# A sequence mixer with expert routing: four passes with 128 chunks of 8 positions each, in place of two passes with chunks of 16

## The diff under test

Chunks have 8 positions and a pass takes one sequence, so that there are four passes of two groups each in place of two passes of four. Each pass has 8 state steps and 7 carry steps, and R, the rows that apply the carried state, has 8 blocks in place of 16. The first carry power is A^8. u has buffers for two passes. States of passes 1 to 3 are copied by ScalarE, as are six of the eight transposed inputs. The products that did no work (`idle_products`) are no longer called. The carries of pass h + 1 stand inside the routing of the second group of pass h, and the early table of tiles stands by itself between groups 5 and 6. The diff, cut to its core:

```diff
--- before.py
+++ after.py
@@ -14,9 +14,10 @@
 P = 128
 RSQRT_MAGIC = 0x5F3759DF
-R_CHAIN = [(0, None, 0, 1), (0, 0, 1, 1), (1, 0, 2, 2), (2, 0, 4, 4), (3, 0, 8, 4), (3, 4, 12, 4)]
-CARRY_STEPS = 6
+R_CHAIN = [(0, None, 0, 1), (0, 0, 1, 1), (1, 0, 2, 2), (2, 0, 4, 4)]
+CARRY_STEPS = 7
+CARRY_POWER = 3
...
-    L = 16
+    L = 8
     CH = T // L
-    HALF = NSEQ * T // (P * L)
+    PASSES = NSEQ * T // (P * L)
     TPG = 4
     GW = TPG * P
     QUADS = L // TPG
-    GROUPS = HALF * QUADS
-    SEQS = NSEQ // HALF
+    GROUPS = PASSES * QUADS
+    SEQS = NSEQ // PASSES
+    HALVES = 2
+    HG = GROUPS // HALVES
+    SPAN = P // E
+    SPANS = GROUPS * TPG // SPAN
...
-    xv = x.rearrange("b t d -> (b t) d").rearrange("(h p l) d -> p h l d", h=HALF, p=P)
-    ov = out.rearrange("b t d -> (b t) d").rearrange("(h p l) d -> p h l d", h=HALF, p=P)
+    xv = x.rearrange("b t d -> (b t) d").rearrange("(h p l) d -> p h l d", h=PASSES, p=P)
...
+                if g >= 2 * QUADS:
+                    pe.wait_ge(z1_ready, QUADS)
...
                 pe.wait_ge(ends_ready[h], n + 1)
-                if h >= 1 and n == 0:
-                    pe.wait_ge(state_ready[h], L - 1)
+                if h == 1 and n == 0:
+                    pe.wait_ge(dest_ready, TOP)
+                elif h == 2 and n == 0:
+                    pe.wait_ge(activated, 2 * GROUPS)
                 mm(ps_carry[h][:, 0:SEQS * (CH - d)].rearrange("p (b c) -> p b c", b=SEQS),
-                   pq[:, 4 + n, 1, :], ends[h][:, :, 1:CH + 1 - d], start=True, stop=True).then_inc(carry_product[h], 1)
+                   pq[:, CARRY_POWER + n, 1, :], ends[h][:, :, 1:CH + 1 - d], start=True, stop=True).then_inc(carry_product[h], 1)
...
+                if g == 1:
+                    pe.wait_ge(ends_ready[1], CARRY_STEPS + 1)
...
@@ -592,111 +611,102 @@
             transpose_x(2)
             square(2)
             state_step(0, 1)
+            square(3)
             state_step(0, 2)
-            gates(2)
+            transpose_x(3)
             state_step(0, 3)
-            square(3)
+            square(4)
             state_step(0, 4)
-            transpose_x(3)
+            square(5)
             state_step(0, 5)
...
             pe.wait_ge(centre_ready, 1)
             pe.wait_ge(gate_in, 16)
...
+            mm(ps_r[:, 0:E], centre[:], gate_sb[:], start=True, stop=True).then_inc(gate_centred, 1)
+            state_step(0, 6)
+            square(6)
+            state_step(0, 7)
+            square(7)
             rows_of_R(0)
...
+            pe.wait_ge(zeros_ready, PASSES)
             carry_step(0, 0)
-            transpose_x(7)
+            gate_u(2)
             carry_step(0, 1)
             square(8)
+            rows_of_R(1)
             carry_step(0, 2)
+            gate_g(2)
+            carry_step(0, 3)
             square(9)
-            carry_step(0, 3)
+            rows_of_R(2)
+            carry_step(0, 4)
+            rows_of_R(3)
+            carry_step(0, 5)
             mixer_out_local(0)
-            carry_step(0, 4)
-            carry_step(0, 5)
+            carry_step(0, 6)
+            gate_u(3)
             pe.wait_ge(route_consts_ready, 7)
             mixer_out_carry(0)
-            rows_of_R(3)
+            gate_g(3)
             tokens(0)
...
             input_step(1, 0)
             input_step(1, 1)
-            mixer_out(2)
             state_step(1, 1)
             state_step(1, 2)
-            gates(6)
-            tokens(2)
+            mixer_out_local(1)
             state_step(1, 3)
-            ranks(1)
+            mixer_out_carry(1)
             state_step(1, 4)
-            mixer_out(3)
             state_step(1, 5)
+            ranks(0)
             state_step(1, 6)
-            gates(7)
-            tokens(3)
             state_step(1, 7)
...
+            tokens(1)
             for n in range(CARRY_STEPS):
                 carry_step(1, n)
...
+                if n % 2 == 0:
+                    transpose_x(4 + n // 2)
+            ranks(1)
+            mixer_out(2)
+            gates(4)
+            tokens(2)
+            gates(5)
+            input_step(2, 0)
+            input_step(2, 1)
+            mixer_out(3)
+            for s in range(1, 4):
+                state_step(2, s)
+            gates(6)
+            ranks(2)
+            tokens(3)
+            for s in range(4, L):
+                state_step(2, s)
+            gates(7)
+            for n in range(CARRY_STEPS):
+                carry_step(2, n)
+            ranks(3)
+            count_rows(HG)
+            for g in range(HG, GROUPS - 2, QUADS):
+                h = g // QUADS
+                mixer_out(g)
                 tokens(g)
+                input_step(h + 1, 0)
+                input_step(h + 1, 1)
                 mixer_out(g + 1)
+                for s in range(1, 4):
+                    state_step(h + 1, s)
                 ranks(g)
+                tokens(g + 1)
+                for s in range(4, L):
+                    state_step(h + 1, s)
+                for n in range(CARRY_STEPS):
+                    carry_step(h + 1, n)
+                ranks(g + 1)
+            mixer_out(GROUPS - 2)
+            tokens(GROUPS - 2)
+            mixer_out(GROUPS - 1)
+            ranks(GROUPS - 2)
             tokens(GROUPS - 1)
...
+            def copy_xT(g):
+                act.wait_ge(x_transposed, g + 1)
+                f(xT[g], ps_xt[:], ACT.Copy).then_inc(xT_ready, 1)
+            def copy_state(h, s):
+                act.wait_ge(state_product[h], s + 1)
+                if s == L - 1:
+                    act.wait_ge(zeros_ready, PASSES)
+                    f(ends[h][:, :, 1:CH + 1], ps_state[s % 2][:, 0:P].rearrange("p (b c) -> p b c", b=SEQS), ACT.Copy)\
+                        .then_inc(ends_ready[h], 1)
+                f(local[h][:, block_of(s)], ps_state[s % 2][:, 0:P], ACT.Copy).then_inc(state_ready[h], 1)
...
             copy_tokens(0)
-            copy_R(4)
+            for s in range(6):
+                copy_state(1, s)
+            normalise_tile(0, 0)
+            copy_state(1, 6)
+            normalise_tile(0, 1)
+            copy_state(1, 7)
+            normalise_tile(0, 2)
+            normalise_tile(0, 3)
+            copy_tokens(1)
+            second_payload(0)
+            for g in range(4, GROUPS):
+                copy_xT(g)
             gate_activations(4)
...
+            normalise_x1(1)
+            copy_tokens(2)
+            second_payload(1)
             gate_activations(5)
-            copy_state(1)
-            copy_state(2)
+            for s in range(4):
+                copy_state(2, s)
             gate_activations(6)
...
+            copy_tokens(3)
+            copy_state(2, 4)
+            copy_state(2, 5)
+            normalise_tile(2, 0)
+            copy_state(2, 6)
+            normalise_tile(2, 1)
+            copy_state(2, 7)
+            normalise_tile(2, 2)
+            normalise_tile(2, 3)
+            second_payload(2)
             gate_activations(7)
...
             normalise_x1(3)
             second_payload(3)
...
+            copy_tokens(4)
+            for s in range(4):
+                copy_state(3, s)
+            copy_tokens(5)
+            copy_state(3, 4)
+            copy_state(3, 5)
+            normalise_tile(4, 0)
+            copy_state(3, 6)
+            normalise_tile(4, 1)
+            copy_state(3, 7)
+            normalise_tile(4, 2)
+            normalise_tile(4, 3)
+            second_payload(4)
+            normalise_x1(5)
+            second_payload(5)
+            copy_tokens(6)
...
             def make_u(g):
                 h, q = g // QUADS, g % QUADS
                 dve.wait_ge(activated, 2 * g + 2)
-                if h >= 1:
-                    dve.wait_ge(state_product[h - 1], (q + 1) * TPG)
-                stt(u[q], tanh_g[g % 2], 1.0, gelu_u[g % 2], ALU.add, ALU.mult).then_inc(u_ready, 1)
+                if h >= 2:
+                    dve.wait_ge(state_product[h - 2], (q + 1) * TPG)
+                stt(u[h % 2 * QUADS + q], tanh_g[g % 2], 1.0, gelu_u[g % 2], ALU.add, ALU.mult).then_inc(u_ready, 1)
...
-            copy_xT(2)
+            copy_state(1)
             make_u(1)
...
+            for s in range(2, L - 1):
+                copy_state(s)
+            dve.wait_ge(zeros_ready, PASSES)
             dve.wait_ge(state_product[0], L)
             cp(ends[0][:, :, 1:CH + 1], ps_state[(L - 1) % 2][:, 0:P].rearrange("p (b c) -> p b c", b=SEQS))\
                 .then_inc(ends_ready[0], 1)
             copy_state(L - 1)
-            add_carry(0, 0)
-            copy_xT(7)
-            for n in range(1, CARRY_STEPS):
+            for n in range(CARRY_STEPS):
                 add_carry(0, n)
+                if n == CARRY_STEPS - 2:
+                    make_u(2)
...
-            def route_group(g, beside=()):
+            def route_group(g, beside=(), every=1, then=()):
                 beside = iter(beside)
+                h, q = g // QUADS, g % QUADS
```

(185 more changed lines are left out.)

113 lines of the change are left out of this document (19 added, 94 removed).

## What the kernel has to compute

```python
u = gelu(x @ W_u.T + b_u) * sigmoid(x @ W_g.T + b_g)
uB = u @ Bm.T
# over the positions of a sequence, from s = 0:
s = s @ A.T + uB_t
y_t = s @ Cm.T + D
x = layernorm(x + y)
# experts: E = 8, the best K = 2 for each token
scores = x @ gate_w
ew, ei = top_k(scores, K);  ew = softmax(ew)
h = gelu(x @ w1[e] + b1[e]);  o = h @ w2[e] + b2[e]
out = sum over the chosen e of  ew * (layernorm(x + o) * ln_g[e] + ln_b[e])
x = layernorm(x + out)
```

## The kernel as it stood

| quantity | value |
|---|---|
| time, median of 3 runs | 269.9 us (268.08 to 270.23) |
| time of the profiled execution | 271.52 us |
| span of the profile | 269.4 us |
| busy: TensorE, VectorE, ScalarE, GpSimd | 224.7, 170.8, 137.3, 148.2 us |
| granted TensorE clock, 0 to 80 us | 1.00 of full speed |
| granted TensorE clock, 80 to 90, 90 to 110, 110 to 120, 120 to 130, 130 to 140 us | 0.94, 0.67, 0.50, 0.68, 1.00 |
| TensorE busy, 70 to 80 and 90 to 100 us | 9.29 and 6.23 of 10 us |

### Its profile

How to read it: one execution, slowest core, us unless ns; L and a number is a source line. 1 busy time by engine, 2 the same in 40 slices (tenths; PEclk the granted TensorE clock), 3 DMA queues, 4 the chain that set the end, 5 groups by cost and what they waited for, 6 DMA issues and landing times.

```text
span 269.4 us, 5569 instructions
## 1 busy us (share of the span) xinstructions
PE 224.7 (83%) x1314; PEld 170.4 (63%) x1317; DVE 170.8 (63%) x908; ACT 137.3 (51%) x404; POOL 148.2 (55%) x185
## 2 busy tenths in 40 slices
PE   3998989988987654879999999999999929997530
PEld 2476865756644544868888888888888814465320
DVE  1245537688737599614887676767676770849973
ACT  2342214765711444583766777677767300425843
POOL 8004900677777777777777777777777770000000
PEclk9999999999999757556999999999999977999795
DMA  5990000111111114532344334333431106900224
GB/s 154 303 303 15 0 0 1 33 50 52 59 50 49 63 49 116 151 98 83 95 114 109 91 101 113 90 95 90 111 99 43 51 29 221 406 9 1 78 78 156
DMA packets 22343, 25.65 MB, mean 95 GB/s; under 512 B 4356, under 2 KB 16537, under 8 KB 22316
## 3 DMA queue, kind: packets, MB, share of 16 engines
q1 hardware_dynamic: 17958, 16.84, 21.2%
q0 software_dynamic: 4320, 8.50, 9.5%
q10 hardware_dynamic: 38, 0.01, 0.0%
HBM read 14.15 MB, written 11.64 MB: 96 GB/s over the span
## 4 chain that ended last, share of the span: by engine, by line
PE 72%; DVE 19%; ACT 4%; issue 2%; DMA 1%; DVEq 0%; ACTq 0%
PE bank L726 16%; PE bank L736 14%; PE bank L738 4%; PE bank L549 3%; PE bank L709 3%; PE bank L783 3%; PE bank L476 3%; PE bank L519 3%; PE bank L456 3%; PE bank L526 3%; PE bank L784 3%; PE bank L457 3%; PE bank L788 2%; PE bank L470 2%; DVE z1T L1141 2%
## 5 line engine op out<-in xcount | busy, mean ns | idle before, releaser
L1548 POOL DMA_INDIRECT y_rows<-powers_then_yb,row_ids x71 | 70.2, 989 | 22.1 <-issue 17.6
L1540 POOL DMA_INDIRECT buckets<-pay,dest x64 | 62.2, 971 | 33.7 <-issue 17.1
L736 PE MATMUL bank<-w_sb,hidden 128*128 x288 | 49.8, 297 | 0.2 <-DVE z1T L1362 0.2
L938 ACT ACTIVATE hidden<-bank,bcol 128x128 f32<-128x128 f32 x144 | 41.0, 371 | 11.4 <-PE bank L726 11.4
L726 PE MATMUL bank<-xbT,x_tok 128*128 128x128 f32 x288 | 45.0, 304 | 1.5 <-ACT xbT L920 0.9
L736 PEld LDWEIGHTS bank<-w_sb,hidden 128*128 128x128 f32 x288 | 39.4, 198 | 3.0 <-issue 0.4
L726 PEld LDWEIGHTS bank<-xbT,x_tok 128*128 128x128 f32 x288 | 38.0, 206 | 4.2 <-ACT xbT L920 1.3
L928 ACT ACTIVATE x_tok<-w_sb 128x256 f32 x72 | 26.3, 432 | 2.3 <-issue 2.3
L1374 DVE SCALAR_TENSOR_TENSOR powers_then_yb<-z1T,powers_then_yb,gbc 128x128 f32<-128x128 f32 x72 | 22.2, 350 | 5.2 <-DVE powers_then_yb L1370 0.3
L1362 DVE TENSOR_TENSOR z1T<-bank,gates_then_xb 128x256 f32<-128x256 f32 x36 | 15.1, 419 | 13.7 <-PE bank L738 13.7
L920 ACT ACTIVATE xbT<-bank 128x512 f32<-128x512 f32 x18 | 10.7, 597 | 20.2 <-PE bank L709 20.2
(11 more groups left out here) (188 smaller groups left out, 404.7 us busy)
## 6 DMA issues: line engine op xcount, KB each, us to landing
gates_then_xb<-buckets SPq DMA_DIRECT2D x72, 64.5 KB
by_token<-y_rows SPq DMA_DIRECT2D x8, 520.0 KB, 6.7
x_tok<-in_L_attn_x_dram SPq DMA_DIRECT2D x8, 256.0 KB, 4.7
out_dram<-out_rows SPq DMA_DIRECT2D x8, 256.0 KB, 2.5
y_rows<-powers_then_yb,row_ids POOLq DMA_INDIRECT x71
w_sb<-in_L_ffn_w_dram SPq DMA_DIRECT2D x1, 1024.0 KB
buckets<-pay,dest POOLq DMA_INDIRECT x64, 2.3
buckets<-pad SPq DMA_DIRECT2D x9, 64.5 KB, 2.6
```

What stands on the lines that cost most here:

```text
L736: mm(ps_o[h][:, i * P:(i + 1) * P], hidden[q % 2][:, s, c, :], w2_sb[:, bass.ds(e * (FC * P) + c * P, P)], start=(c == 0), stop=False)
L938: ins = f(hidden[q % 2][:, s, c, :], ps_hid[(q % 2) * 2 + s // 2][:, at:at + P], ACT.Gelu, bias=bcol[:, bass.ds(e[s] * FC + BIAS_ROW + c, 1)])
L1540: pool.indirect_dma_start(buckets, bass.IndirectOffsetOnAxis(ap=dest[:, k, t:t + 1], axis=0), pay[k][:, t, :], None).then_inc(scattered[g ...
L1548: pool.indirect_dma_start(y_rows, bass.IndirectOffsetOnAxis(ap=row_ids[q][:, s:s + 1], axis=0), yb[q][:, s, :], None, bounds_check=TOKENS ...
```

## Timing with the edit

Change in run time: +4.3%.

The changed kernel takes 284.7 us (median of four runs, 279.8 to 287.2) against 270.1 us for the kernel before: a ratio of 1.043, 95% interval 1.035 to 1.051. It is slower. The ratios in this document compare fast runs alone (here those of 279.8 and 282.5 us of the changed kernel); the two medians would give 1.054. The four runs of the same program lie 7.4 us apart, in the order of TensorE's mean granted clock: 0.900 at 279.8 us, 0.885 at 282.5, 0.864 at 286.9 and 287.2.

The account below looks back on a forecast made before the run. The end of routing was taken to bound the kernel: last pass's z1T at 104 us, early table 4 and two groups 15 put it at 123, 7 us late; the clock added 2. Forecast 279 us, range 269 to 286.

Parts of the forecast that it names:

- the gates of pass 2: In pass 2 the last gates stand before the carries and group 2's routing: 5 us more, a period of 26.4 us.
- the end of routing: Last destinations, after which the experts' loop starts: forecast at 123 us, 7 us late; nothing changes behind it.
- The gain at the front: First pass walks 8 positions instead of 16, saving 6.8 us before give-backs; first z1T at 35 us instead of 40.3.
- The seventh carry step: One more carry step in the first pass, 0.90 us; with squarings and gate products packed tighter, it gives back some gain.
- The line of a pass: From z1T to next pass's z1T: routed group, token products and copy, four states, seven carries, mixer product; 21.4 us.
- The clock term: Without idle products TensorE's clock may fall sooner than at 85 us: 2 us more.

## Looking back

### Why the direction was right and the clock was mis-sized

The main cause of the slowdown is TensorE's clock. With four passes TensorE waits for VectorE and ScalarE through one stretch of carries in each of passes 1 to 3, and in each the granted clock fell from full to half speed; the mixer product right behind the carries then took 3.6 to 3.8 us instead of 1.9 to 2.0. Putting back idle products beside the carries, and nothing else but the waits that place them, held the clock at 1.00 up to 100 us and brought the kernel from 286.9 to 274.9 us, against 267 to 268 us for the kernel before on the same chips: 12.0 us of the 19.2 us (286.9 less 267.7) that the change costs there. Below, a period is the time from the z1T that opens one pass (VectorE's sum of mixer output and input, with which routing begins) to the z1T that opens the next.

- **Direction and size.** 279 us were forecast, 9 us over the kernel before; 284.7 us were measured, 14.6 us over it, inside the stated range. With the clock held up to 100 us the kernel still took 274.9 us, 8 us over the kernel before, so the longer line that the forecast named, with the gates of pass 2 in it, makes the kernel slower by itself. That the time stayed in the range is in part luck: a front better than forecast hid part of the clock's price, and on another chip the same kernel took 286.9 us, past the range.
- **What bounds the kernel.** The forecast said that the change is worth what it moves the end of routing. The last destinations moved by 16.5 us (115.8 to 132.3) and the span by 16.0: right.
- **The gain at the front was too small.** The first pass was to end 5.3 us earlier, net; it ended 8.9 us earlier (40.3 to 31.4 us). The forecast priced eight states left out at 0.85 us each, 6.8 us, a pace of the second pass. In the first pass of the kernel before, the states came every 1.2 us (first to fifteenth product 15.2 to 32.2 us), with other products between them, and the first carry step moved from 33.5 to 22.3 us, 11.2 us earlier. The seventh carry step, with squarings and gate products between the steps, gave back 2.3 us.
- **The line of a pass was nearly right, but only at full clock.** Periods of 21.4, 26.4 and 21.4 us were forecast; with idle products holding the clock the trace shows 21.6, 29.4 and 20.9. In the changed kernel itself it was 24.7, 33.5 and 24.3.
- **The clock term failed.** The forecast gave 2 us to the missing idle products; they were worth 12.0 us, so the term was too small by 10 us. It supposed that the clock would fall earlier, once; it fell in each of three passes, and each period grew by 3.0 to 4.1 us. The kernel before loses only 1.9 us (268.9 against 266.9) without its idle products: there the clock fell behind the last carry of its one exposed stretch (carries with nothing else on TensorE), and the next pass's z1T came only 0.4 us later after the first pass's. So the idle products' absence alone does not decide, and neither does the number of stretches; why the clock falls among the carries in the new order was not tested. The front's 3.6 us beyond the forecast hid part of this miss.
- **The gates of pass 2.** They were to add 5 us to one period, which at full clock was about 8 us longer than its neighbours. With two gates moved out of the line, and the idle products in, the kernel took 269.1 us, a ratio of 1.009 (1.004 to 1.013): 5.8 us less. That period fell by 3.4 us, to 26.0, and is still over 4 us longer than its neighbours; what makes up that rest was not tested. The two profiles differ by 4.5 us: routing ends 1.8 us earlier, and the other 2.7 us go with a higher clock in the first expert batches (1.00 against 0.83 and 0.50), which was not tested by itself.
- **What the seven carries cost is shown in part.** With one carry step in place of seven in passes 1 to 3 (those doublings left out) and the idle products in, the kernel took 266.8 us, 8.1 us less than with seven, and each period fell by about 2 to 3 us. The six steps left out had taken 5.6 us a pass, but in passes 1 and 3 idle products in their place stood on the line, 2.97 us of them in pass 3, so there the fall is a lower bound; in pass 2 the routing of the second group set the line, and 2.7 us were saved. Without the idle products the same cut gave 272.4 us, and there the carries' own time and the clock's could not be parted.

The carries' low clock fits what the Trainium skill says in "TensorE: Matmul & The Clock Gate", section "What's actually happening": the clock has two levels and follows how busy the engine has lately been. The trace agrees, with 0.97 busy us of the 3 us ahead of a fall to half speed. The same page of the Trainium skill, in the section "Loop structure matters more than you think", marks a VectorE copy behind dense products as harmless and a long DMA wait as harmful. Here the products were not dense, and no DMA wait is in the stretch: waits on VectorE of under half a microsecond, one per carry step, behind one of 1.48 us on ScalarE, went with the fall.

### What to carry to other kernels

Count how many stretches of a schedule leave TensorE with one small product per round trip to another engine, since splitting work into more passes multiplies them, and each can cost the clock as well as the wait (here 3.0 to 4.1 us a pass). Read the granted clock beside the busy share, and where products ran at half clock, look at what the engine waited for just before. When a reordering loses time, put filler products into its waits first: that parts the price of the clock from the price of the order. Then check that the fillers fit into the waits: two behind a carry step cost its line nothing here, fourteen in place of six steps took 2.97 us of it.

### What the hardware showed that was not expected

The clock fell during a chain whose single waits were short: two carry steps of 0.47 us in 0.93 us each, behind a wait of 1.48 us, and the third already took 0.78 us. Idle products did not always prevent this: with the gates moved out of the line of pass 2 the clock stood at 0.50 from 92 to 94 us, in pass 3, although two idle products stood behind each carry step as before.

The changed kernel also ran 7.4 us apart on one chip (279.8 to 287.2 us), with mean granted clocks of 0.900 to 0.864, and only 1.4 us apart on another (286.5 to 287.9 us). The kernel before ran 7.6 us apart there (265.2 to 272.8 us), with clocks of 0.950 and 0.903 at the two ends. So one run is not the time of either kernel; what sets the spread was not tested.
